# Attention with q and k in two fp32r parts, two heads in the row halves of the PE array, and the other stages as jobs between its steps

## The edit

q and k go into two fp32r parts (high and low) instead of three bf16 parts, with three products instead of six: a head's stack has 48 rows, 50 with the maximum. Two heads lie in rows 0 to 49 and 64 to 113 of one stack. The steps are ordered by batch, query half and group of four heads (16 blocks of 8 steps); maxima run 12 steps ahead of the exponentials, of two heads at a time, and PE alternates a maximum's half of an odd head with the turned scores of an even one, and the other way round. The products with v are issued in two halves of 256 queries. All else (half of the first batch's projections, all of the second's, the transposes, the output projection, the first two token groups' second norm, four chunks of the MLP) is cut into jobs with fixed places between the steps; jobs and turned scores share PSUM banks 4 to 6. The bias of v goes into that of the output projection. The MLP's arithmetic stays as it was.

```diff
-TERMS = [(0, 0), (0, 1), (1, 0), (0, 2), (2, 0), (1, 1)]
+TERMS = ((0, 0), (0, 1), (1, 0))
...
+    KC = S // P
+    NB = B * 2 * NG
+    STEPS = NB * KC
+    LEAD = 4
+    FIRST = -(KC + LEAD)
+    ORDER = (0, 2, 1, 3)
+    KS = len(TERMS) * HD
...
+            stack = sa("stack", [P, NG, 2, 2 * S], F32R)
+            parts = sa("parts", [P, 4, DC, S], F32R)
...
+        early = [("T", 0, 0), ("T", 0, 1), ("Q", 0, 0), ("K", 0, 0), ("T", 1, 0), ("T", 1, 1), ("Q", 1, 0), ("K", 1, 0)]
...
+        for i, job in enumerate([("Q", 0, 1), ("K", 0, 1), ("Q", 1, 1), ("K", 1, 1),
+                                 ("V", 0, 0), ("V", 0, 1), ("V", 1, 0), ("V", 1, 1)]):
+            put(job, FIRST + i)
...
+        for i, job in enumerate([(k, tg, c) for c in range(DC) for tg in (2, 3) for k in "QK"]
+                                + [("V", tg, pair) for tg in (2, 3) for pair in range(2)]):
+            put(job, 11 + 2 * i)
+        for n in range(NB - 1):
+            put(("U", n, 0), KC * (n + 1) + 1, "a")
...
+            def max_half(s, odd, half):
...
+                rows = slice(64 * odd, 64 * odd + KS)
+                at = h * 512 + qc * P
+                mm = nc.tensor.matmul(psum[:, 2 * (1 - odd) + half, :], stack[rows, g, p, at:at + P],
+                                      stack[rows, g, p, S + half * 512:S + (half + 1) * 512], start=True, stop=True)
...
+            def scores(s, o):
...
+                bank = start_of(("E", s, o))
+                rows = slice(64 * odd, 64 * odd + KS + 2)
+                nc.tensor.matmul(psum[:, bank, :], stack[rows, g, p, S + kc * P:S + (kc + 1) * P],
+                                 stack[rows, g, p, h * 512:(h + 1) * 512], start=True, stop=True).then_inc(s_full[bank], 1)
...
+            def weighted_values(s, half):
...
+                for j in range(HG):
+                    queries = slice(256 * half, 256 * half + 256)
+                    mm = nc.tensor.matmul(psum[32 * j:32 * j + 32, PV_BANK, queries], v_pad[:, g, kc, j, :],
+                                          probs[:, s % 2, j, queries], start=(kc == 0 and half == 0),
+                                          stop=(kc == KC - 1), skip_group_check=True)
...
+            for s in range(FIRST, STEPS):
...
+                max_half(s, 1, 0)
+                scores(s + 1, 0)
+                max_half(s, 1, 1)
+                scores(s + 1, 1)
+                for job, piece, pieces in extras.get((s, "a"), ()):
+                    work(job, piece, pieces)
+                weighted_values(s, 0)
+                max_half(s, 0, 0)
+                scores(s + 1, 2)
+                max_half(s, 0, 1)
+                scores(s + 1, 3)
+                weighted_values(s, 1)
+                for job, piece, pieces in extras.get((s, "b"), ()):
+                    work(job, piece, pieces)
+                if s >= STEPS - 11 and s % 2 and s < STEPS - 3:
+                    hidden(0, (s - (STEPS - 11)) // 2)
...
+            def exponentials(s, o):
...
+                nc.scalar.activation(probs[:, s % 2, ORDER[o], :], psum[:, bank, :], ACT.Exp, scale=SCALE).then_inc(probs_ready, 1)
...
+            def row_max(s, odd):
...
+                nc.vector.reduce_max(neg_col[:, pair % 2, 4 * odd + qc:4 * odd + qc + 1],
+                                     psum[:, at:at + 2, :].rearrange("p a q -> p (a q)"), AX_X,
+                                     negate=True).then_inc(max_done, 1)
```

More of the change, by code:

```diff
@@ L171, in layer_program @@
[L171 to L179, removed]
+        s_full = {bank: sem(f"s_full{bank}") for bank in (4, 5, 6, 7)}
@@ L202, in layer_program @@
[L202 to L219, removed]
@@ L235, in layer_program @@
[L235 to L251, removed]
@@ new lines, in layer_program, with take, place_jobs @@
+        place, occupants = {}, {4: [], 5: [], 6: [], 7: []}
+        def take(free, job):
+            bank = free.pop(0)
+            place[job] = bank, len(occupants[bank])
+            occupants[bank].append(job)
+            return bank
+        def place_jobs():
+            free = [4, 5, 6]
+            for job in early:
+                free.append(take(free, job))
+            for s in range(FIRST, STEPS):
+                for half in range(2):
+                    if 0 <= s + 1 < STEPS:
+                        for o in (2 * half, 2 * half + 1):
+                            free.append(take(free, ("E", s + 1, o)))
+                    for job, piece, pieces in extras.get((s, "ab"[half]), ()):
+                        if piece == 0:
+                            take(free, job)
+                        if piece == pieces - 1:
+                            free.append(place[job][0])
+            for job in tail_a:
+                free.append(take(free, job))
+            last_of_scores = [occupants[4][-1], occupants[5][-1]]
+            free = [6, 7]
+            for job in tail_b:
+                free.append(take(free, job))
+            return last_of_scores
@@ new lines, in layer_program, with pair_of, block_of @@
+        last_of_scores = place_jobs()
+        def pair_of(s):
+            return divmod(s + KC + LEAD, 4)
+        def block_of(n):
+            b, rest = divmod(n, 2 * NG)
+            return b, rest // NG, rest % NG
+        FULL_JOBS = [("Q", 0, 1), ("K", 0, 1), ("Q", 1, 1), ("K", 1, 1)] + [
+            (k, tg, c) for c in range(DC) for tg in (2, 3) for k in "QK"] + [
+            ("X", ch, c) for ch in range(TG) for c in range(DC)]
+        DIRECT_JOBS = [("Q", 0, 0), ("K", 0, 0), ("Q", 1, 0), ("K", 1, 0)]
@@ new lines, in _ @@
+            sp.wait_ge(low_ready, len(DIRECT_JOBS))
+            load_group(0)
+            load_group(1)
+            store_max(0)
+            store_max(1)
+            sp.wait_ge(full_split, 4)
+            load_group(2)
+            store_max(2)
+            load_group(3)
+            for pair in range(3, 12):
+                store_max(pair)
+            for g in range(NG):
+                sp.wait_ge(full_split, 8 + 4 * (g // 2))
+                sp.wait_ge(pv_step, 2 * KC * (NG + g + 1))
+                load_group(g)
+                if g == 0:
+                    sp.wait_ge(v_ready, 8 + 4)
+                    sp.wait_ge(full_split, 12)
+                    for dst, src in ((w1_sb, w1), (w2_sb, w2)):
+                        sp.dma_start(dst[:, :, :], src.rearrange("(c k) n -> k c n", k=P)).then_inc(mlp_w_in, 16)
+                for pair in range(12 + 2 * g, 14 + 2 * g):
+                    store_max(pair)
@@ new lines, in add_bo, with move_v @@
+            def add_bo(tiles):
+                for t in tiles:
+                    nc.gpsimd.tensor_tensor(x_sb[:, t, :], x_sb[:, t, :], bo_all[:, :], ALU.add).then_inc(bo_added, 1)
+            def move_v(g):
+                pool.wait_ge(v_ready, 8 + 4)
+                pool.wait_ge(pv_step, 2 * KC * (NG + g + 1))
+                nc.gpsimd.tensor_copy(v_pad[:, g, :, :, 0:HD],
+                                      v_raw[:, :, g * 64:(g + 1) * 64].rearrange("p k (j d) -> p k j d", j=HG)
+                                      ).then_inc(v_moved, 1)
@@ L445, in split_weight @@
                 nc.gpsimd.tensor_tensor(low[:, :, :], w[:, :, :], high[:, :, :], ALU.subtract).then_inc(w_split, 1)
+            for r in range(4):
+                split_full(r)
+            split_neg(0)
+            split_neg(1)
+            pool.wait_ge(bo_ready, 1)
+            pool.wait_ge(xhat_ready, NT // 2)
+            add_bo(range(0, KC))
+            split_neg(2)
+            pool.wait_ge(xhat_ready, NT)
+            for i in range(2):
+                add_bo(range(KC + 4 * i, KC + 4 * i + 4))
+                split_neg(3 + i)
@@ new lines, in _ @@
+            for r in range(4, 12):
+                split_full(r)
+                if r % 2:
+                    split_neg(5 + (r - 5) // 2)
+            for pair in range(9, 12):
+                split_neg(pair)
+            for g in range(NG):
+                move_v(g)
+                split_neg(12 + 2 * g)
+                split_neg(13 + 2 * g)
+            for pair in range(20, 24):
+                split_neg(pair)
+            for r in range(12, 14):
+                split_full(r)
+            split_neg(24)
@@ L447, in _ @@
+            for r in range(14, 16):
+                split_full(r)
+            for pair in range(25, 30):
+                split_neg(pair)
+            pool.wait_ge(mlp_w_in, 32)
+            pool.wait_ge(pv_step, 2 * KC * 14)
             split_weight(0, w1_high, w1_low, w1_sb)
-            refill_v(NG - 1)
-            pool.wait_ge(v_group_ready, 2 * NG)
+            split_neg(30)
             split_weight(1, w2_high, w2_low, w2_sb)
+            split_neg(31)
+            for r in range(16, 20):
+                split_full(r)
@@ new lines, in three_products, with hidden @@
+            def three_products(out, w, v, first, last):
+                for i, (a, c) in enumerate(((0, 0), (0, 1), (1, 0))):
```

(243 more changed lines are left out.)

1069 lines of the change are left out of this document (394 added, 675 removed).

## The computation

```python
xn = modulate(layernorm(x), shift_a, scale_a)        # shift and scale from cond @ wt_attn + bt_attn
q, k, v = xn @ wq + bq, xn @ wk + bk, xn @ wv + bv   # each (B, H=16, S=1024, 16)
scores = jnp.einsum('bhqd,bhkd->bhqk', q, k) / math.sqrt(hd)
attn = jax.nn.softmax(scores, axis=-1)
out = jnp.einsum('bhqk,bhkd->bhqd', attn, v)
x = x + (out @ wo + bo)
xn = modulate(layernorm(x), shift_f, scale_f)
x = x + (gelu(xn @ w1 + b1) @ w2 + b2)
```

## The kernel as it stood

| | |
|---|---|
| median of 3 runs | 600.1 us (599.95 to 600.34) |
| span of the profiled execution | 600.4 us |
| PE, weight loads | 559.7 us (93%), 241.6 us (40%) |
| DVE, ACT, POOL | 430.4 us (72%), 365.2 us (61%), 80.0 us (13%) |
| chain that ended last | PE 84%, DVE 9%, ACT 4% |

### Its profile

One profiled execution on the slowest core, in us unless ns is written; L12 is line 12 of the kernel. 1 busy time (PEld: TensorE's weight loads), 2 busy tenths in 40 slices (PEclk: granted clock), 3 DMA queues, 4 the chain that ended last, 5 costly groups with the idle time before them and its releaser, 6 DMA issues.

```text
span 600.4 us, 8067 instructions
## 1 busy us (share of the span) xinstructions
PE 559.7 (93%) x2882; PEld 241.6 (40%) x2882; DVE 430.4 (72%) x582; ACT 365.2 (61%) x684; POOL 80.0 (13%) x73
## 2 busy tenths in 40 slices
PE   2688888899999999999999999999989899999996
PEld 2345335232222222222222222222225337788885
DVE  6677889788888888888888888888823456861461
ACT  1251535677777777777777777777786874442240
POOL 9141258400000000100000000040031000000000
PEclk9997989999999999999999999999999999999999
DMA  8516111221122112121131122100000000010111
GB/s 269 177 29 103 27 27 29 36 44 28 29 39 41 28 27 39 29 41 28 30 53 28 28 36 46 28 0 2 2 0 2 1 1 1 1 35 0 35 35 35
DMA packets 21848, 22.00 MB, mean 37 GB/s; under 512 B 8594, under 2 KB 14900, under 8 KB 21812
## 3 DMA queue, kind: packets, MB, share of 16 engines
q1 hardware_dynamic: 20476, 19.95, 17.1%
q10 hardware_dynamic: 1336, 1.58, 0.8%
HBM read 6.70 MB, written 2.10 MB: 15 GB/s over the span
## 4 chain that ended last, share of the span: by engine, by line
PE 84%; DVE 9%; ACT 4%; issue 1%; DMA 0%; POOL 0%; DVEq 0%; SPq 0%; ACTq 0%
PE psum L682 21%; PE psum L507 20%; PE psum L480 18%; PE psum L604 15%; DVE row_max L1007 4%; PE psum L549 3%; DVE attn_sb L953 3%; PE psum L591 2%; ACT work L852 2%; PE psum L557 2%; PE psum L708 1%; PE psum L494 1%; DVE neg_max L1013 1%; DVE neg_max L1016 1%; PE psum L642 1%
## 5 line engine op out<-in xcount | busy, mean ns | idle before, releaser
L1007 DVE TENSOR_REDUCE row_max<-psum 128x1 f32<-128x1024 f32 x256 | 302.3, 1219 | 64.1 <-PE psum L480 62.6
L852 ACT ACTIVATE work<-psum 128x512 f32<-128x512 f32 x512 | 276.9, 596 | 92.0 <-PE psum L507 87.2
L507 PE MATMUL psum<-stack 98*128 98x512 bf16 x512 | 189.3, 383 | 1.4 <-ACT v_all L807 1.0
L480 PE MATMUL psum<-stack 96*128 96x512 bf16 x512 | 176.8, 383 | 11.1 <-DVE row_max L1007 7.8
L682 PE MATMUL psum<-work,v_group 128*32 128x512 f32 x1024 | 136.4, 605 | 3.1 <-ACT work L852 2.8
L507 PEld LDWEIGHTS psum<-stack 98*128 98x128 bf16 x512 | 47.9, 97 | 175.2 <-ACT work L852 141.9
L480 PEld LDWEIGHTS psum<-stack 96*128 96x128 bf16 x512 | 49.0, 98 | 54.4 <-DVE row_max L1007 16.3
L416 POOL TENSOR_TENSOR v_group<-v_all,bv_wide 128x272 f32 (+1 forms) x16 | 12.1, 760 | 316.8 <-PE psum L682 316.8
L682 PEld LDWEIGHTS psum<-work,v_group 128*32 128x32 f32 x1024 | 20.1, 108 | 44.8 <-issue 35.1
L1139 DVE CAST hid_high<-hid_full 128x512 fp32r<-128x512 f32 x32 | 13.5, 422 | 32.8 <-ACT hid_full L906 32.4
L906 ACT ACTIVATE hid_full<-psum,cols 128x512 f32<-128x512 f32 x32 | 21.5, 690 | 18.8 <-PE psum L604 18.8
(11 more groups left out here) (89 smaller groups left out, 433.5 us busy)
## 6 DMA issues: line engine op xcount, KB each, us to landing
stack<-parts SPq DMA_DIRECT2D x192, 64.0 KB, 2.4
w_sb<-in_L_cond_w SPq DMA_DIRECT2D x2, 1024.0 KB, 9.6
out_dram<-x_sb SPq DMA_DIRECT2D x8, 256.0 KB, 2.2
x_sb<-in_x ACTq DMA_DIRECT2D x2, 512.0 KB, 5.9
x_sb<-in_x SPq DMA_DIRECT2D x2, 512.0 KB, 7.4
stack<-neg_max_t SPq DMA_DIRECT2D x64, 2.0 KB
wt_sb<-in_L_cond_wt_attn ACTq DMA_DIRECT2D x1, 512.0 KB, 6.3
wt_sb<-in_L_cond_wt_ffn SPq DMA_DIRECT2D x1, 512.0 KB, 8.7
```

Source lines behind the costliest of these rows:

```text
L480: last = nc.tensor.matmul(psum[:, 2 * (qc % 2) + half, :], stack_flat[0:KS, head_in_stack(slot, j, 0, qc * P, P)], stack_flat[0:KS, head_i ...
L507: last = nc.tensor.matmul(psum[:, st_bank(tile), :], stack_flat[0:KS + 2, head_in_stack(slot, j, 1, kc * P, P)], stack_flat[0:KS + 2, head ...
L852: nc.scalar.activation(probs[:, tile // HG % 2, tile % HG, :], psum[:, st_bank(tile), :], ACT.Exp, scale=SCALE).then_inc(probs_ready, 1)
L1007: nc.vector.reduce_max(row_max[:, j % 2, qc:qc + 1], psum[:, at:at + 2, :].rearrange("p a q -> p (a q)"), AX_X).then_inc(smax_read, 1)
```

## Measured

Run time went up by 6.4%.

The changed kernel is slower: 638.9 us against 600.2, a ratio of 1.0638 (95% interval 1.0615 to 1.0661). Its four runs lie two at 638.9 us and two near 659; the ratio and the profile are of the two at 638.9.

What follows compares the result with a forecast made beforehand. PE's stream was taken as the bound, at 2.5 us a step after the change. First maxima 40, leading steps 30, 128 steps with extras 360 and tail 117 sum to 547, said as 545 us, 8 times in 10 from 518 to 585.

Steps and rivals of the forecast that it cites:

- Row halves overlap, and four pairs cost 0.9 to 1.5 us: In a step, eight score matmuls cost about four if row halves overlap: 0.9 us, or 1.5 with serial weight loads.
- Weight loads may stay serial: In a step's score matmuls, weight loads of 0.19 us may not overlap, lifting 0.9 us to 1.5.
- 2.5 us a step: Each step, with DVE, ACT and PE all near 2.4 us, takes 2.5 us before extras, against 2.89 before.
- Twelve leading steps of 2.5 us: Between the first maxima and the 128 steps, 12 leading steps of 2.5 us make 30 us.
- Some 40 us of extras: Over the loop of 128 steps, projections, transposes and hidden chunks add some 40 us.
- Extras add rather than hide: In the steps, PE's order locks the engines, so projections, transposes and hidden chunks, some 40 us, add to the time.
- the second batch's projections fill PE's idle time: Projections that stood ahead of the steps now go into PE's idle time within them; no separate size given.
- The tail stays near 117 us: The part behind the last step was claimed to stay near 117 us.
- The strongest way to the slower side: In the steps, row halves don't overlap, PE needs 2.8 us plus projections: 610 us in total; chance of slower 0.13.

## Afterwards

### Why the prediction was wrong: a clean step has the forecast size, but half clock was put at nothing and the extras too low

The forecast was 545 us: the sum of the first column, rounded. The kernel took 638.9, its profiled span 637.0. The last column is the kernel with three edits: PE's wait for the first stack filled with products that nobody reads, the late rows of maxima split first, and the square root (with its table loads) left out within the steps. Its column is of the shortest of ten runs (592.8 us; the median is 600.0).

| us | forecast | kernel before | changed kernel | with the three edits |
|---|---|---|---|---|
| to the first maxima | 40 | 46.9 | 37.4 | 39.1 |
| from there to the first turned scores (leading steps) | 30 | 60.5 | 60.2 | 34.4 |
| 128 steps | 360 | 388.6 | 436.5 | 416.2 |
| tail | 117 | 104.4 | 102.9 | 101.2 |
| span | 547 | 600.4 | 637.0 | 590.9 |

**The main cause of the slower time: the new order makes PE wait at places, stretches at half clock follow, and what stands in them takes about 1.75 times as long.** The kernel before spent 12 us at half clock, the changed one 126, of which 75 lie on end, from 29 to 104 us. A half step takes 2.16 us at half clock and 1.23 at full, so the 126 us hold about 54 us of loss; that is an estimate from these rows. With the three edits the loss against the kernel before was gone: a median of 600.0 us against 600.5, ratio 0.9955 (0.9916 to 0.9993). That run also leaves out a square root that the kernel before does, so for the first two edits alone it is not shown that they make up for the whole loss. Three places were measured:

- *The wait for the first stack.* PE idles 9.1 us until the first stack has landed; the clock falls in this wait and stays at half through all leading steps. With the wait filled, and nothing else changed, the same leading work took 34.9 us instead of 60.2, though it began 2.5 us later. That it is the clock and not the wait is shown, since the first stack came no earlier. The whole kernel fell from 638.9 us to a median of 625.4.
- *Late rows of negated maxima.* A row goes from PE over ACT, POOL's split and SP's store into the stack. POOL did a projection's split or bias additions first, and PE waited three times, 9.5 us together, with half clock behind. With POOL's order changed alone, the waits fell to 1.7 us, the first four blocks of steps took 117.1 us instead of 132.6, and the kernel fell from 638.9 us to a median of 625.5.
- *Table loads.* Two of 1.28 us around a square root stop the exponentials and with them PE; 20 us at half clock follow. The block of steps there took 33.3 us, and 22.9 with the square root left out (there, with the other edits). Such a wait does not always bring the clock down: the kernel before makes the same two loads among its steps and stays at 1.00.

The Trainium skill's page "TensorE: Matmul & The Clock Gate", section "HAM oscillation — how this bites in real kernels", describes the start of this: a wait for data throttles PE, and the work behind it starts at half rate. The trace agrees so far, by the granted clock of 0.50 from within the 9.1 us wait on. That PE then stayed at 0.50 for the whole 60.2 us of leading steps, busy in 57.9 of them, is this trace's own finding, and why the clock did not come back is open.

**Step by step.**

- *"Row halves overlap, and four pairs cost 0.9 to 1.5 us": right.* Pairs start within 0.01 us of each other, and four products take 0.66 us, or 1.32 us a step; with both heads of a pair in the same half four products took 1.14. The Trainium skill's "TensorEngine Tiling (Array Packing)", section "Theoretical Speedup", gives up to 2x for contractions of at most 64; here it is 1.14 / 0.66 = 1.73 for a group.
- *"Weight loads may stay serial": wrong.* Loads of the two halves also start together (0.18 us each). Why a pair still takes 0.33 us, and not the 0.22 us of the MLP's products, is open.
- *"2.5 us a step": right.* A clean step, one without jobs, is 2.46 us at full clock, against 2.89 before.
- *"Twelve leading steps of 2.5 us": the step that failed first.* It priced them like the later steps, and put half clock at nothing without a reason. At full clock they take 34.4 us, PE's projections in eight of them included; at half clock 60.2. The later steps had the same term at nothing: 20.3 us of their 436.5 went with the three edits.
- *"Some 40 us of extras": mis-sized.* With the three edits the steps take 416.2 us, so 416 - 128 x 2.46 = 101 us beyond clean steps. In that run's trace PE is busy 79 us with jobs within the steps (transposes 28, projections 27, output projections 14, MLP 10) and waits 13 us; that leaves 9 us, which the half clock could make up.
- *"Extras add rather than hide": right for the most part.* Leaving out 12.7 us of projection work took 8.5 us from the blocks it stood in, all at full clock. The forecast's other sentence, that the second batch's projections fill PE's idle time, held for the remaining third only.
- *"The tail stays near 117 us": mis-sized.* Cut in the same way, the kernel before's own tail is 104.4 us and the changed one's 102.9. By luck these 14 us hid a part of the miss.
- *The strongest way to the slower side, 610 us for row halves that don't overlap:* the side was right and the reason was not, so that the time came out on this side is luck. Without overlap, on top of the three edits, the kernel took 919.4 us, 570 of the span's 916.7 us at half clock.

What stays open: how fast the change would be with the clock at full speed throughout. Taking the estimated 54 us from the span gives 583 us, and for the kernel before, with 12 us at half clock, 595: a gain of about 2%, far from the 545 of the forecast. No run shows it. The best kernel that does all the work of the reference but that square root, with two further waits filled or moved, reached a ratio of 0.9881 (0.9826 to 0.9936) to the kernel before. Its waits only moved: faster steps overtook SP's queue, where stack loads of 0.6 to 1.2 us each stood ahead of the next row's stores, and a store took 6.45 us beside other loads.

### What to carry to other kernels

When a change makes PE wait at places, look for its first wait and read the granted clock behind it: a wait of 9 us cost another 25 here, since the work behind it held the full clock when it had it, but did not win it back within 60 us. Before the order of work is packed more tightly, trace the longest path from one engine over the others and a DMA queue back to PE, and let nothing that can wait stand ahead of it on any queue. Price jobs put between the steps of a loop at most of their time (two thirds here) unless PE has measured idle time there, and add them up from the rows of the kernel before.

### What the runs showed of the hardware that was not expected

- A busy PE does not by itself have the full clock: PE was busy for 57.9 of 60.2 us in the leading steps, and for 100 of 100 us in a stretch of the kernel with both heads in one row half, at 0.50 throughout.
- The same leading work ran at 0.96 to 1.00 when PE came into it at full clock.
- Products of 48 and 50 rows in one row half start 0.24 us apart in the middle of a group; its first and last take 0.34 and 0.32 us to the next start.
- SP takes 0.6 to 1.2 us to issue a store of a row or a load of a stack. A row's 2 KB from SBUF to SBUF land in 1.6 us, and in one case in 6.45 us, where the DMA engines had been 0.91 busy for 10 us.
